# Sparse attention with a top-64 indexer: score products ahead of the weighing of values on TensorE, and their relu between the two exponents on ScalarE

## Chip, cores and metric

One core of one Trainium2 chip runs the whole layer. The metric is the device time of one execution in microseconds.

## The reference

A pre-norm transformer layer on x of 4 x 1024 x 128 floats: `x += attention(layernorm(x))`, then `x += ffn(layernorm(x))`. The attention has 16 heads of 8 channels with rotary positions. Each row may look only at the 64 keys that an indexer picks:

```
dots = einsum('bthd,bsd->bths', iq, ik)          # 4 index heads of 64 channels
index_scores = sum(relu(dots) * iw[..., None], axis=2)
masked_scores = where(causal, -1e9, index_scores)
top_idx = top_k(masked_scores, 64)               # per row
logits = einsum('bhtd,bhsd->bhts', Q, K) / sqrt(8) + (0 if picked else -1e30)
out = einsum('bhts,bhsd->bhtd', softmax(logits), V) @ wo.T
```

The feed-forward part is 128 to 512 with gelu and back to 128.

## The kernel before

The program has three stages. The first (to about 197 us) projects all four batches and scores and selects batch 0. The second (about 197 to 677 us, `attend_all`) attends batch b and, in batches 0 to 2, scores and selects batch b + 1 (and part of b + 2) beside it. The third finishes the feed-forward part. Only the second stage is touched.

**Attention of a batch** is 48 steps (`STEPS`): 4 head groups of 4 heads, 2 halves of 512 query rows, and in a half g the key tiles j = 0 to 4g + 3. Keys lie on partitions, query rows on the free axis. A step's width is 512 columns, and 384, 256, 128 on the last three key tiles of each half, where the causal corner cuts it. So the widths of a head group are 512, 384, 256, 128 (half 0) and 512 five times, 384, 256, 128 (half 1). Steps 3, 11, 15, 23, 27, 35, 39 and 47 end a group (`GROUP_END`).

For step k the four engines do this:
- TensorE, `logits` (L1174): two halves p, each of two heads, in a pair of PSUM banks of its own (`pair_banks`, two pairs). Each half is 4 quarter products with the selection's mask (L1188) and 4 quarter products of keys and queries (L1192). A half waits at L1186 until the exponent of the same half of the step before has read its bank pair. The last product signals `s_sc`.
- ScalarE, `exponents` (L1316): for each half wait for `s_sc`, then one exponential over 2 heads (L1321), which signals `s_p`. The result goes into `probs`, a ring of 3.
- TensorE, `weigh` (L1197): waits for both exponents of its step and sums values in `ps_o` (L1208, 4 products side by side).
- At a group's end ScalarE copies `ps_o` out (`copy_out`, L1328), TensorE turns it one step later (`turn_out`, L1225) and VectorE divides by the sum (`normalise`, L1436 and L1439).

**Score products** (`Selection.dots`, L268) make the index scores of the next batch: a chunk is one query tile by up to 512 keys for two index heads. All chunks use one pair of PSUM banks, `dots_ps`, so a chunk waits until the relu of the chunk before has read it. ScalarE takes the relu (`keep_positive`, L279) into `relu`, a ring of two chunks. GpSimd multiplies by the weights and adds (`combine`, L322 to L327), and frees the ring. VectorE finds 8 maxima at a time and strikes them out, 8 rounds (`select`, L348 and L351); it never reads PSUM for this. The chunks are laid out over the steps by `chunks_of(b, k)`:
- batch 0: steps 0 to 10 have at least one each (four in step 3, two in steps 1 and 6), then 13, 15, 16, 17, 19, 20, 21, 23;
- batches 1 and 2: steps 0, 1, 4 (two small ones), 5, 6, 8, 9, 10, 13, 15, 17, 18, 19, 21, 24;
- batches 0 and 1 hold besides the first 8 chunks of batch b + 2: steps 31, 32 (two), 34, 36, 39, 41, 43.

The order on each engine is written out by hand. TensorE's in a batch (L1241 to L1258): logits of step k + 1, in steps 0 and 1 a first `turn_selection` (which turns the chosen mask, L1139), the weighing of step k, a second `turn_selection`, `turn_out`, then the score products of the step. ScalarE's (L1337 to L1349): both exponents of step k + 1, `take_turned` (copies a turned mask, L1334), `copy_out`, then the relus of the step. The turns form a chain: each waits until the one before it has been copied, by VectorE and ScalarE in turn.

SyncE loads the queries and keys of the head group after next when the logits of a head group are done (`load_head_group`), and in head group 2 the index operands `idx` of batch b + 2 (`next_index`), which the chunk in step 31 needs.

The last batch has no score products and an order of its own (`last_batch`).

Of the kernel before, what the change touches and what calls it, by code (L numbers as in the profile page):

```python
# [43 lines left out]
NSTEP, NCHUNK, NPAIR = len(STEPS), len(CHUNKS), 2 * len(STEPS)  # L44
# [48 lines left out]
def turned_blocks(v):  # L93

    g = int(v >= 2)
    return [(j, max(4 * g, j), 4 * g + 4) for j in (2 * v - 4 * g, 2 * v - 4 * g + 1)]
# [69 lines left out]
def chunks_of(b, k):  # L166


    if b == 0:
        out = [(1, c) for c in [*FIRST_AT.get(k, []), *CHUNKS_AT[k]]]  # L170
    else:
        out = [(b + 1, c) for c in BEHIND_AT[k]]
    if b + 2 < B:
        out += [(b + 2, c) for c in AHEAD_AT[k]]
    return out
# [816 lines left out]
def attend_all(nc, t, ident, identb, sel, v_all, q_op, k_op, bound, s_qk, rows, ffn, front):  # L992


    with ExitStack() as ctx:
# [33 lines left out]
        def wait_turned(eng, b, v):  # L1029

            eng.wait_ge(s_hid[v % 2], NTURN // 2 * b + v // 2 + 1)
# [93 lines left out]
        def _(pe):  # L1125
            def turn_selection(b, v, normalised):


                pe.wait_ge(s_sel, TILES * b + (TILES // 2 if v < 2 else TILES))

                pe.wait_ge(s_norm, normalised)
                if v:
                    wait_turned(pe, b, v - 1)
                else:
                    pe.wait_ge(s_hid[1], NTURN // 2 * b)
                at = 0
                for j, lo, hi in turned_blocks(v):
                    for i in range(lo, hi):
                        last = nc.tensor.transpose(turn_bank[:, at:at + P], hidden[:, i, P * j:P * (j + 1)], identb[:])  # L1139
                        at += P  # L1140
                last.then_inc(s_turned, 1)
# [99 lines left out]
            def batch(b, maxima):  # L1241
                begin(b, 0, maxima)
                for k in range(NSTEP):

                    if k + 1 < NSTEP:
                        begin(b, k + 1, maxima)
                    if k in TURNS:
                        turn_selection(b, TURNS[k][0], NGRP * b)
                    weigh(b, k)
                    if k in TURNS:  # L1250
                        turn_selection(b, TURNS[k][1], NGRP * b)
                    if k - 1 in GROUP_END:
                        turn_out(b, GROUP_END.index(k - 1))
                    for n, c in chunks_of(b, k):
                        sel.dots(pe, n, c)
                    if k in NEXT_TURNS:
                        turn_selection(b + 1, NEXT_TURNS[k], NGRP * b + NGRP - 1)
                turn_out(b, NGRP - 1, True)  # L1258
# [54 lines left out]

        @block.scalar
        def _(act):
            def exponents(b, k, banks=2):  # L1316
                t0, wd = span(k)
                act.wait_ge(s_pv, NSTEP * b + max(k - PB + 1, 0))
                for p in range(2):
                    act.wait_ge(s_sc, NPAIR * b + 2 * k + p + 1)  # L1320
                    nc.scalar.activation(probs[:, k % PB, 2 * p:2 * p + 2, 0:wd],  # L1321
                                         pair_banks[(2 * k + p) % banks][:, :, 0:wd],
                                         ACT.Exp, scale=LOGIT_SCALE).then_inc(s_p, 1)

            def copy_out(b, n):
                act.wait_ge(s_pv, NSTEP * b + GROUP_END[n] + 1)
                act.wait_ge(s_ot, NGRP * b + max(n - 1, 0))
                nc.scalar.copy(out_t[:, n % 2], ps_o[:]).then_inc(s_oc, 1)  # L1328

            def take_turned(b, v):  # L1330

                act.wait_ge(s_turned, NTURN * b + v + 1)
                for dst, src in turned(v):
                    last = nc.scalar.copy(dst, src)  # L1334
                last.then_inc(s_hid[1], 1)

            def batch(b):  # L1337
                exponents(b, 0)
                for k in range(NSTEP):
                    if k + 1 < NSTEP:  # L1340
                        exponents(b, k + 1)
                    if k in TURNS:
                        take_turned(b, TURNS[k][1])
                    if k in GROUP_END:
                        copy_out(b, GROUP_END.index(k))
                    for n, c in chunks_of(b, k):
                        sel.keep_positive(act, n, c)
                    if NEXT_TURNS.get(k) == 1:
                        take_turned(b + 1, 1)  # L1349

            take_turned(0, 1)
            for b in range(B - 1):
                batch(b)
            exponents(B - 1, 0, 3)
            exponents(B - 1, 1, 3)
            for k in range(NSTEP):
                if k + 2 < NSTEP:
                    exponents(B - 1, k + 2, 3)
                if k in TURNS:
                    take_turned(B - 1, TURNS[k][1])  # L1360
                if k in GROUP_END:
                    copy_out(B - 1, GROUP_END.index(k))
# [365 lines left out]
```

## Time and profile before

| | us |
|---|---|
| median of 3 runs | 745.3 (742.4 to 745.48) |
| the profiled execution, its own time | 747.15 |
| its span in the profile | 745.4 |
| mean granted clock of TensorE | 0.926 of full speed |

The span runs from the first to the last instruction. `ps_s` is the logits' PSUM, `probs` their exponents, `dots_ps` the score products, `relu` their positive part, `ps_o` the weighed values. PEld is the loading of weights into TensorE, which overlaps its products. In a timeline the number in brackets is the time that the engine sat idle before the line, with what ended it; equal instructions in a row are merged (x4), and the second number is then the time from the first's start to the last's end. PEclk is the granted clock as a share of 2.4 GHz.

### The profile page before, as it was taken

The numbers are of one execution on the slowest core, as the hardware profiler recorded it, in microseconds if no ns is written. First come the engines' busy times: TensorE is split into PE (matmuls) and PEld (weight loads), VectorE is DVE, ScalarE is ACT, GpSimd is POOL, SyncE is SP. The second block draws the span as 40 slices with busy tenths as digits, with TensorE's granted clock in tenths as the row PEclk, the third lists the DMA queues.
The fourth block names the chain that finished last, engine by engine and source line by source line (L and its number), as shares of the span: only waits on it lengthen the run. The fifth ranks groups of instructions, "written<-read, shape, count | busy, mean of one in ns | idle before, by whom it ended". The sixth has DMA issues, their size and how long they took to land. (4 is left out here: it accounts for less than half of the span.)

```text
span 745.4 us, 15875 instructions
## 1 busy us (share of the span) xinstructions
PE 604.3 (81%) x6060; PEld 244.8 (33%) x6060; DVE 492.0 (66%) x1144; ACT 486.0 (65%) x746; POOL 324.6 (44%) x427
## 2 busy tenths in 40 slices
PE   4787788830478898998998898989998888987997
PEld 3333333310222222323222233222223333334775
DVE  4668776699348598786798976968995333432511
ACT  3576666611266687777887877887887776773342
POOL 2378767743279583564766445766200000000100
PEclk9988687975599999999999999999999999998999
DMA  7022124471000308303124423031135423000011
GB/s 206 1 85 85 43 91 124 139 238 43 3 1 2 86 16 140 99 15 76 41 47 99 107 52 87 1 87 45 42 86 103 96 67 94 23 28 6 29 43 42
DMA packets 30689, 50.70 MB, mean 68 GB/s; under 512 B 2928, under 2 KB 22416, under 8 KB 27536
## 3 DMA queue, kind: packets, MB, share of 16 engines
q1 hardware_dynamic: 30608, 49.63, 26.0%
q8 instruction: 50, 0.82, 0.4%
q14 instruction: 31, 0.25, 0.1%
HBM read 36.47 MB, written 13.11 MB: 67 GB/s over the span
## 5 line engine op out<-in xcount | busy, mean ns | idle before, releaser
L1321 ACT ACTIVATE probs<-ps_s 128x1024 f32<-128x1024 f32 (+3 forms) x352 | 268.4, 816 | 45.9 <-PE ps_s L1192 44.2
L351 DVE MATCH_REPLACE8 index<-best,index 128x256 f32<-128x256 f32 (+7 forms) x256 | 188.2, 743 | 0.0
L348 DVE MAX8 best<-index 128x8 f32<-128x256 f32 (+7 forms) x256 | 180.5, 747 | 11.5 <-DVEq L206 11.4
L1208 PE MATMUL ps_o<-probs,v_op 128*9 128x512 f32 (+3 forms) x1536 | 161.7, 494 | 5.3 <-ACT out_t L1328 4.8
L1188 PE MATMUL ps_s<-hidden_t,identb 64*64 64x512 bf16 (+3 forms) x1408 | 121.9, 344 | 31.0 <-ACT probs L1321 27.3
L268 PE MATMUL dots_ps<-idx 64*128 64x512 f32 (+3 forms) x384 | 94.2, 569 | 36.0 <-ACT relu L279 33.2
L1192 PE MATMUL ps_s<-q_op,k_op 51*64 51x512 bf16 (+3 forms) x1408 | 117.1, 329 | 0.3 <-issue 0.3
L327 POOL TENSOR_TENSOR index<-index,relu 128x512 f32<-128x512 f32 (+3 forms) x108 | 108.5, 1004 | 9.0
L279 ACT ACTIVATE relu<-dots_ps 128x1024 f32<-128x1024 f32 (+3 forms) x96 | 78.0, 813 | 49.5 <-PE dots_ps L268 35.0
L1188 PEld LDWEIGHTS ps_s<-hidden_t,identb 64*64 64x64 bf16 x1408 | 41.0, 106 | 147.8 <-ACT probs L1321 88.2
L324 POOL TENSOR_SCALAR relu<-relu,iw_cur 128x512 f32<-128x512 f32 (+3 forms) x108 | 64.5, 597 | 43.9 <-POOLq L206 43.7
L968 POOL TENSOR_TENSOR rstdf<-varf,powerf 128x4 f32<-128x4 f32 x8 | 8.1, 1011 | 169.1 <-DVE varf L961 169.1
L780 PE MATMUL psx<-xT,w 128*128 128x512 f32 x112 | 64.7, 716 | 2.5 <-ACT kept L653 2.3
L268 PEld LDWEIGHTS dots_ps<-idx 64*128 64x128 f32 x384 | 30.6, 195 | 86.9 <-ACT relu L279 55.3
L322 POOL TENSOR_SCALAR index<-relu,iw_cur 128x512 f32<-128x512 f32 (+3 forms) x36 | 21.2, 589 | 69.5 <-POOLq L206 69.5
L1436 DVE RECIPROCAL recip<-ps_t 128x16 f32<-128x16 f32 x32 | 8.2, 255 | 61.8 <-PE ps_t L1225 61.7
L1139 PE MATMUL ps_t<-identb,hidden 128*128 128x128 bf16 x144 | 13.4, 236 | 39.6 <-DVE ps_o L1486 37.4
L1607 ACT ACTIVATE h<-psf,b 128x512 f32<-128x512 f32 x32 | 22.0, 688 | 35.9 <-PE psf L1571 35.2
L1192 PEld LDWEIGHTS ps_s<-q_op,k_op 51*64 51x64 bf16 x1408 | 42.1, 108 | 7.4 <-issue 1.3
L1208 PEld LDWEIGHTS ps_o<-probs,v_op 128*9 128x9 f32 x1536 | 22.9, 88 | 64.7 <-issue 41.4
L660 ACT CAST parts<-rot 128x512 bf16<-128x512 f32 x16 | 9.9, 618 | 47.6 <-POOL rot L738 47.6
L780 PEld LDWEIGHTS psx<-xT,w 128*128 128x128 f32 x112 | 23.4, 228 | 35.1 <-issue 30.3
(106 smaller groups left out, 680.7 us busy)
## 6 DMA issues: line engine op xcount, KB each, us to landing
q_op<-q_parts SPq DMA_DIRECT2D x32, 192.0 KB
k_op<-k_parts SPq DMA_DIRECT2D x32, 192.0 KB
index_rows<-kept SPq DMA_DIRECT2D x6, 768.0 KB, 5.0
q_op<-q_parts SPq DMA_DIRECT2D x32, 128.0 KB
k_op<-k_parts SPq DMA_DIRECT2D x32, 128.0 KB
q_parts<-parts SPq DMA_DIRECT2D x8, 384.0 KB, 2.7
k_parts<-parts SPq DMA_DIRECT2D x8, 384.0 KB, 2.6
idx<-index_rows SPq DMA_DIRECT2D x6, 512.0 KB, 7.5
```

The costliest lines, as they stand in the source:

```text
L268: last = self.nc.tensor.matmul(self.dots_ps[:, e, 0:wd], self.idx[rows, d, P * i:P * (i + 1)], self.idx[rows, 2, c0:c0 + wd], start=True, ...
L279: self.nc.scalar.activation(self.relu[:, at:at + 2, 0:wd], self.dots_ps[:, :, 0:wd], ACT.Relu).then_inc(self.s_relu, 1)
L324: chain.link(nc.gpsimd.tensor_scalar(r, r, weight, 0.0, ALU.mult, ALU.add))
L327: last = nc.gpsimd.tensor_tensor(dst, dst, r, ALU.add)
L348: chain.mark(nc.vector.max(self.best[:, e], scores))
L351: chain.mark(nc.vector.match_replace(scores, self.best[:, e], scores, TAKEN))
L780: nc.tensor.matmul(ps[:, bank], w[:, COL[name]:COL[name] + P], xT[:, n % 3], start=True, stop=True).then_inc(s_mm[phase], 1)
L1188: nc.tensor.matmul(pair[out, e, 0:wd], identb[rows, rows], hidden_t[rows, j, t0:t0 + wd], start=True, stop=False)
L1192: last = nc.tensor.matmul(pair[out, e, 0:wd], k_op[part, r, 2 * p + e, P * j + rows.start:P * j + rows.stop], q_op[part, r, 2 * p + e, t0: ...
L1208: last = nc.tensor.matmul(ps_o[VW * hl:VW * hl + DK + 1, t0 - BANK * g:BANK], v_op[:, b % 2, j, HL * hg + hl, :], probs[:, k % PB, hl, 0:w ...
L1321: nc.scalar.activation(probs[:, k % PB, 2 * p:2 * p + 2, 0:wd], pair_banks[(2 * k + p) % banks][:, :, 0:wd], ACT.Exp, scale=LOGIT_SCALE).t ...
L1607: nc.scalar.activation(h[:, n % 2, m], ps[:, (NH * n + m) % RING], ACT.Gelu, bias=ffn.b1[:, m:m + 1]).then_inc(s_g, 1)
```

## The change

In `batch` on TensorE the score products of step k are issued directly behind the logits of step k + 1, and the weighing of step k, the second turn and `turn_out` come after them. On ScalarE `exponents` takes the halves that it should issue; the relus of step k now stand between the two exponents of step k + 1, and `take_turned` and `copy_out` behind the second. In the last step of a batch there are no exponents, and nothing but the place of the score products changes. The last batch is as it was.

```diff
--- before.py
+++ after.py
@@ -1246,13 +1246,13 @@
                         begin(b, k + 1, maxima)
                     if k in TURNS:
                         turn_selection(b, TURNS[k][0], NGRP * b)
+                    for n, c in chunks_of(b, k):
+                        sel.dots(pe, n, c)
                     weigh(b, k)
                     if k in TURNS:
                         turn_selection(b, TURNS[k][1], NGRP * b)
                     if k - 1 in GROUP_END:
                         turn_out(b, GROUP_END.index(k - 1))
-                    for n, c in chunks_of(b, k):
-                        sel.dots(pe, n, c)
                     if k in NEXT_TURNS:
                         turn_selection(b + 1, NEXT_TURNS[k], NGRP * b + NGRP - 1)
                 turn_out(b, NGRP - 1, True)
@@ -1313,10 +1313,10 @@
 
         @block.scalar
         def _(act):
-            def exponents(b, k, banks=2):
+            def exponents(b, k, banks=2, pairs=(0, 1)):
                 t0, wd = span(k)
                 act.wait_ge(s_pv, NSTEP * b + max(k - PB + 1, 0))
-                for p in range(2):
+                for p in pairs:
                     act.wait_ge(s_sc, NPAIR * b + 2 * k + p + 1)
                     nc.scalar.activation(probs[:, k % PB, 2 * p:2 * p + 2, 0:wd],
                                          pair_banks[(2 * k + p) % banks][:, :, 0:wd],
@@ -1338,13 +1338,15 @@
                 exponents(b, 0)
                 for k in range(NSTEP):
                     if k + 1 < NSTEP:
-                        exponents(b, k + 1)
+                        exponents(b, k + 1, pairs=(0,))
+                    for n, c in chunks_of(b, k):
+                        sel.keep_positive(act, n, c)
+                    if k + 1 < NSTEP:
+                        exponents(b, k + 1, pairs=(1,))
                     if k in TURNS:
                         take_turned(b, TURNS[k][1])
                     if k in GROUP_END:
                         copy_out(b, GROUP_END.index(k))
-                    for n, c in chunks_of(b, k):
-                        sel.keep_positive(act, n, c)
                     if NEXT_TURNS.get(k) == 1:
                         take_turned(b + 1, 1)
 
```

## Rows read from the trace of the kernel before

Times in a timeline are us from the span's start, then us of the line. L268 is the score product D, L1188 and L1192 are logits, L1208 is the weighing W, L1225 is turn_out, L279 the relu R, L1321 the exponents E, L322 the first of GpSimd's work on a chunk.

**Rows 1.** The page, busy us (share of the span) and instructions.

```profile
PE 604.3 (81%) x6060; PEld 244.8 (33%) x6060; DVE 492.0 (66%) x1144; ACT 486.0 (65%) x746; POOL 324.6 (44%) x427
```

**Rows 2.** Windows by stage: us, busy us of each engine, PEclk, DMA share, GB/s.

```profile
204.00:250.00 46.00, 36.72 (x370) 12.42 (x368) 24.97 (x90) 30.24 (x46) 39.53 (x61) 0.91 0.07 17
...
334.00:453.00 119.00, 106.52 (x1316) 34.47 (x1316) 99.29 (x223) 95.43 (x135) 68.55 (x96) 1.00 0.30 68
453.00:565.00 112.00, 100.66 (x1286) 32.26 (x1287) 96.12 (x219) 90.09 (x126) 47.88 (x62) 1.00 0.24 58
```

**Rows 3.** The waits: who waited for whom, us in total, times, longest.

```profile
PEld ps_s L1188 <- ACT probs L1321: 88.2, 135, 2.4
...
DVE recip L1436 <- PE ps_t L1225: 61.7, 21, 9.1
...
ACT relu L279 <- PE dots_ps L268: 35.0, 49, 2.3
```

**Rows 4.** VectorE in order of time at the end of batch 0: start, us, what.

```profile
338.57 0.76 DVE L1407 COPY hidden_t<-ps_t 128x512 bf16<-128x512 bf16 x2 [3.15 <-PE ps_t L1139]
```

**Rows 5.** TensorE in order of time, batch 1, steps 18 and 19.

```profile
386.38 1.13 PE L268 MATMUL dots_ps<-idx 64*128 64x512 f32 x4
387.44 0.41 PE L1188 MATMUL ps_s<-hidden_t,identb 64*64 64x512 bf16 x4
...
387.89 0.39 PE L1188 MATMUL ps_s<-hidden_t,identb 64*64 64x512 bf16 x4
...
388.43 1.05 PE L1208 MATMUL ps_o<-probs,v_op 128*9 128x512 f32 x8
389.41 1.13 PE L268 MATMUL dots_ps<-idx 64*128 64x512 f32 x4
```

**Rows 6.** ScalarE in order of time, the same stretch.

```profile
387.55 1.03 ACT L279 ACTIVATE relu<-dots_ps 128x1024 f32<-128x1024 f32 x1 [0.39 <-PE dots_ps L268]
388.47 1.93 ACT L1321 ACTIVATE probs<-ps_s 128x1024 f32<-128x1024 f32 x2
```

**Rows 7.** Groups by shape: the exponents, busy us, mean ns of one.

```profile
L1321 ACT ACTIVATE probs<-ps_s 128x1024 f32<-128x1024 f32 x176 | 171.3, 1029 | 29.8 <-PE ps_s L1192 29.3
...
L1321 ACT ACTIVATE probs<-ps_s 128x512 f32<-128x512 f32 x56 | 31.6, 602 | 5.0 <-PE ps_s L1192 4.8
```

**Rows 8.** TensorE in order of time, batch 1, step 10, narrow logits.

```profile
365.30 0.25 PE L1188 MATMUL ps_s<-hidden_t,identb 64*64 64x128 bf16 x4
...
365.44 0.23 PE L1188 MATMUL ps_s<-hidden_t,identb 64*64 64x128 bf16 x4
...
365.65 0.62 PE L1208 MATMUL ps_o<-probs,v_op 128*9 128x256 f32 x8
366.20 1.13 PE L268 MATMUL dots_ps<-idx 64*128 64x512 f32 x4
```

**Rows 9.** TensorE and ScalarE in order of time, batch 1, step 24.

```profile
400.97 0.66 PE L1225 MATMUL ps_t<-ident,out_t 128*128 128x128 f32 x4
...
401.56 1.13 PE L268 MATMUL dots_ps<-idx 64*128 64x512 f32 x4
...
402.73 1.02 ACT L279 ACTIVATE relu<-dots_ps 128x1024 f32<-128x1024 f32 x1 [1.37 <-PE dots_ps L268]
```

**Rows 10.** ScalarE in order of time, batch 1, step 1.

```profile
344.51 1.02 ACT L279 ACTIVATE relu<-dots_ps 128x1024 f32<-128x1024 f32 x1 [0.53 <-PE dots_ps L268]
```

**Rows 11.** TensorE in order of time, batch 0, step 31.

```profile
298.26 0.49 PE L268 MATMUL dots_ps<-idx 64*128 64x128 f32 x4 [2.45 <-DMA idx<-index_rows]
```

**Rows 12.** ScalarE and GpSimd in order of time, batch 0, steps 6 to 8.

```profile
235.97 0.38 ACT L279 ACTIVATE relu<-dots_ps 128x256 f32<-128x256 f32 x1 [3.67 <-POOL index L327]
...
238.06 1.04 ACT L279 ACTIVATE relu<-dots_ps 128x1024 f32<-128x1024 f32 x1
...
239.43 0.70 POOL L322 TENSOR_SCALAR index<-relu,iw_cur 128x512 f32<-128x512 f32 x1
```

**Rows 13.** Windows, batch 0, at its low clock.

```profile
249.00:253.00 4.00, 4.00 (x40) 1.49 (x36) 0.96 (x4) 1.98 (x4) 1.69 (x4) 0.57 0.51 98
```

## The prediction, made before the change was run

> **What bounds the kernel now.** I first read the busy shares: TensorE 604 us of 745, ScalarE 486 [rows 1]. No engine is full, so the bound has to be found by stage. The change acts only in batches 0, 1 and 2, between 201 and 565 us; the last batch and the feed-forward stage hold no score products. By stage [rows 2], in batches 1 (334 to 453 us) and 2 (to 565) the clock is 1.00, TensorE is busy 90% of the time and ScalarE 80%. Then I read the waits [rows 3]. The weight load of the next logits waits 88 us for exponents, the relu waits 35 us for its score product: these two engines take turns holding each other, and none of these waits is over 3 us. VectorE is no bound: it waits 62 us for turned outputs [rows 3], and at the end of batch 0 it has been done for 3.15 us when TensorE turns the selection [rows 4].
>
> Names: in step k TensorE issues the logits of step k+1 in two halves L0 and L1, the weighing W of step k, and a score product D where the plan has one. ScalarE issues the two exponents E0 and E1 of step k+1 and the relu R.
>
> The two timelines at full width [rows 5, 6] show the present period of a step with D. D starts at 386.38, L0 at 387.44, L1 at 387.89, W at 388.43, the next D at 389.41: D 1.06, L0 0.45, L1 0.54, W 0.98, together 3.03 us with no gap, so **TensorE sets it**. R starts 1.17 after D, and the exponents 0.92 after R. ScalarE is idle 0.39 us there. A step without D costs ScalarE 1.94 us and TensorE 1.97, about even.
>
> **The change.** It adds and removes nothing: no instruction, transfer or semaphore. D moves ahead of W, of turn_out and of the second turn_selection; R moves between E0 and E1, ahead of take_turned and copy_out. Two dependencies decide. L1 of the next step needs its bank freed by E1, and E1 now stands behind R. D stands behind L1. So a chain closes: D, R, E1, next L1, next D. Before, R was the last thing of its step and touched only E0, whose L0 had been issued after D.
>
> *Price of one link at full width.* D start to R start 1.17, R to E1 start 0.92 [rows 5, 6], E1 itself 1.03 [rows 7], its end to L1's start 0.05 (estimate: a product that ends at 387.51 releases its relu at 387.55 [rows 5, 6]), L1 0.54. Sum 3.71 against 3.03 now: **+0.68**, 0.70 in round numbers. TensorE fills the time behind D with W and L0 and then stands idle some 0.7 us. In general a link costs 0.06 + R + E1 - W - L0, of which, for 512 and 256 columns, E1 is 1.03 and 0.60 [rows 7], R the same as an exponent of as many elements (1.02 beside 1.03 [rows 6, 7]), W 0.98 and 0.55 and L0 0.45 and, at 128, 0.14 [rows 5, 8]. Other widths lie on the line between: E1 0.83 and 0.38, W 0.76 and 0.33, L0 0.35 and 0.25.
>
> *Price of a run of steps with D.* The first D of a run starts earlier by the W in front of it (and by turn_out, 0.59 us [rows 9], where the step before last ended a group). The last link leaves one more exponent, E1, behind R and ahead of E0: 0.97, 0.76, 0.53 or 0.31 by width. So a lone D at full width gains 0.98 and loses 0.97, **nothing**; it costs only where the next D follows in the next step.
>
> *Batch 1* has D in steps 0, 1, 4 to 6, 8 to 10, 13, 15, 17 to 19, 21, 24, and 31 to 43 with gaps. Links: 4 to 5 0.45 (the small D comes early, but its relu now waits for E0, 0.4), 5 to 6 0.70, 8 to 9 0.48, 9 to 10 0.57, 17 to 18 0.49, 18 to 19 0.70; sum 3.4. Ends of runs: 4 to 6 -0.58 (turn_out is passed), 8 to 10 -0.66, 13 -0.23, 21 -0.23, 24 -0.79 (now ScalarE idles 1.37 there [rows 9]), 17 to 19 nothing; 15 costs 0.35, since ScalarE has no idle time there to give; sum -2.1. Steps 0 and 1 hold the turns of the selection: R of step 1 starts at 344.51 now, with 0.53 us of idle time before it [rows 10]. With the new order take_turned of step 0 waits for E1 and for the third turn, and the fourth turn waits for it; counted through, the logits of step 4 come 0.65 late. That makes 1.9. Steps 31 to 43 come to 0.1: at 31 D waits for its index operands (2.45 us in batch 0 [rows 11]), and the wait now stands in front of W, +0.8; against that 34 -0.24, 36 -0.79 (turn_out), 39 +0.35. **Batch 1 +2.0, batch 2 +1.9** (nothing past 24).
>
> *Batch 0.* Up to 250 us GpSimd sets the pace (busy 39.5 of 46 us [rows 2]) and ScalarE waits for it inside R, 3.67 us at 235.97 [rows 12]. Behind that R now come E1 (0.97), L1, D: the R that starts at 238.06 would start at 239.05, so GpSimd takes its input up at 240.1 instead of 239.43 [rows 12], and by the same links the next one 1.6 us later. The stretch ends 1.7 us later. Then links 15 to 16 0.12 (turn_out was there already), 16 to 17 0.49, 19 to 20 0.80, 20 to 21 0.91, ends 0.3, steps 31 to 43 0.1. **Batch 0 +4.4.**
>
> Sum 8.3 us. Twice I walked a stretch instruction by instruction (steps 8 to 12 and 24 to 28 of batch 1), and each gave a few tenths less than the formula; I take **+7**. The profiled execution took 747.15 us beside a span of 745.4; the median of the runs is 745.3, which is 1.85 below it. 747.15 + 7 = 754.15, and on the median **752.3**.
>
> *What is costed at nothing.* The earlier D finds its bank free, since the R of the step before lies ahead of the E1 for which L1 waited. VectorE: its 3.15 us of slack at a batch's end cover the later turn_out; without them up to 1.8 us a batch more. SyncE's queue: the head-group loads, and the index loads behind them, start with the logits and move with them. The bounds: a link costs at least nothing, if E1 hides it, and at most a whole exponent, 0.97. There are 16 links (4, 6 and 6), counted at 9.1 in all; the lower bound takes those and 1.4 of GpSimd's stretch off, -2 for the whole, the upper adds 6.
>
> *The clock.* TensorE's granted clock is 1.00 throughout batch 1, though it is idle a tenth of the time there, and 0.57 from 249 to 253 us in batch 0 [rows 2, 13]. The links put in idle times of 0.7 us between some 3 us of work, like those that batch 1 has already, so the sum has no term for it. The Trainium skill, TensorE: Matmul & The Clock Gate, "A second HAM failure mode: psum-queue depth-cycling", says that small idle times between groups of matmuls, if they come often, make the clock go up and down. By the rows the change costs nothing there; by that rule the runs of links would be slower still.
>
> **The rivals.** *It comes out even* (0.25): the gains at the ends (turn_out passed, ScalarE's idle 0.4 to 1.4 us filled [rows 6, 9]) are as large as I count or larger, and the links cost half. 8.3 less half of 9.1, less 1 of GpSimd's, is +2 to +3, 748 on the median. The relu's 35 us of waiting [rows 3] speak for it, the full-width timeline against it. *Faster* (0.07): the chain does not close, because the E1 held back is not what L1 waits for last; then only the ends of runs count, -2 us, 743. It decides where W and L0 on TensorE (1.43) last as long as R and E1 behind D (2.1); the widths say no, only the turns could do it. *The clock drops* (0.06): 4 us at 0.57 [rows 13] cost 1.7 us; one such in each of the six runs of batches 1 and 2 gives +10 more, 762. Against it speaks the clock of 1.00 there. That the change does nothing of what it says is not open: each engine's order is what the code issues.
>
> **How the numbers follow.** A measurement of this kernel can tell about 0.5%, 3.7 us, from no change. The forecast case has 0.62, all of it above +3.7; with the clock rival, slower has 0.68. Even 0.25, faster 0.07. The range for 8 in 10 goes from +1 (most of the even case in it) to +13 (the links at their upper bound): 746 to 758.5. The forecast case alone: 749.5 to 756.
>
> **What would show it.** Right: the weight load's wait for exponents grows from 88 to about 100 us, the relu's 35 us shrink by some 5, in full-width runs D follows D by 3.7 instead of 3.03, the clock stays 1.00 in batches 1 and 2, each of these takes 2 us more, and batch 0 takes 4 more. Wrong: D to D stays 3.03 in a full-width run, or R waits longer than before, or the clock falls in batches 1 and 2, or what batch 0 loses until 250 us is made up by 334.

## The result and the profile after

The changed kernel takes **766.8 us** (median of 4, 764.8 to 769.2) where the kernel before takes 745.4: ratio 1.030, 95% interval 1.026 to 1.034. That is slower, as forecast, but by 21 us and not by 7, and outside the range of 746 to 758.5. The profiled execution took 769.17 us with a span of 767.4; the one of before, 747.15 with 745.4. I compare these two.

Busy shares first, from the page of the kernel after:

```profile
PE 614.7 (80%) x6060; PEld 242.3 (32%) x6060; DVE 488.3 (64%) x1144; ACT 489.3 (64%) x746; POOL 324.6 (42%) x427
```

The instructions are as many as in [rows 1]. TensorE is 10 us longer busy with the same products: part of them ran at a lower clock. Its waits, against [rows 3]:

```profile
PEld ps_s L1188 <- ACT probs L1321: 107.8, 154, 2.7
DVE recip L1438 <- PE ps_t L1225: 92.8, 24, 10.3
```

and, from the list of the costliest groups, the relu's:

```profile
L279 ACT ACTIVATE relu<-dots_ps 128x1024 f32<-128x1024 f32 (+3 forms) x96 | 77.8, 810 | 55.2 <-PE dots_ps L268 46.0
```

The logits' wait for exponents grew by 20 us, where I had said 12. The relu's wait grew as well, from 35 to 46, where I had said that it would shrink.

The stages, in windows from a batch's start to its last copy; the first window leaves out 2 us of batch 0, whose first logits start at 193.99 (us, busy us of each engine, PEclk, DMA share, GB/s), against [rows 2]:

```profile
196.00:339.70 143.70, 120.75 (x1328) 37.33 (x1328) 97.09 (x219) 100.63 (x142) 85.71 (x126) 0.93 0.21 45
339.70:469.40 129.70, 113.42 (x1316) 35.09 (x1316) 98.02 (x223) 96.13 (x135) 68.60 (x96) 0.95 0.28 62
469.40:586.20 116.80, 103.36 (x1284) 31.86 (x1284) 94.71 (x218) 91.00 (x126) 48.61 (x62) 0.99 0.24 56
```

The clock in batches 1 and 2 is 0.95 and 0.99 and no longer 1.00. To see where, I divide a batch at its eight copies of `ps_o` (L1328). The starts of these copies in the two traces give the us of each head group's half (the first number of batch 0 is counted from its first logits, at 196.64 before and 193.99 after, and goes to the copy of step 11; a batch's steps 0-3 are counted from the last copy of the batch before); "late" is the kernel with a later plan that the experiments come to:

```
steps        0-3  4-11  12-15 16-23 24-27 28-35 36-39 40-47
b0 before    51.97 (0-11) 10.24 20.78  7.59 20.56  8.36 17.36
b0 after     53.13 (0-11) 10.30 23.84  7.22 25.29  9.05 16.84
b1 before    15.01 21.59  8.73 20.52  8.79 18.51  8.36 17.36
b1 after     15.57 24.32  9.88 21.56  8.25 24.24  9.04 16.84
b2 before    15.01 21.60  8.73 20.52  8.78 15.73  7.23 14.20
b2 after     15.57 24.33  9.87 21.56  8.39 15.73  7.23 14.20
b1 late, before's order
             15.01 21.59  8.73 20.52  8.79 16.35  9.19 17.43
b1 late, changed order
             15.57 24.37  9.88 21.56  8.25 16.52  9.46 18.05
```

Batch 0 lost 8.8 us, batch 1 10.8, batch 2 5.1: 24.7 together. Of these, 10.5 are steps 28 to 35 of batches 0 and 1 (4.7 and 5.7). Two windows of these steps in batch 1, the idle stretch and what follows:

```profile
426.00:429.00 3.00, 0.86 (x16) 0.14 (x8) 3.00 (x5) 1.20 (x2) 0.00 (x0) 0.95 0.65 218
429.00:438.00 9.00, 8.40 (x58) 2.85 (x60) 9.00 (x13) 3.79 (x6) 4.15 (x11) 0.50 0.05 17
```

TensorE in order of time, at the turn from the one to the other:

```profile
429.12 0.80 PE L268 MATMUL dots_ps<-idx 64*128 64x128 f32 x4 [2.26 <-DMA idx<-index_rows]
429.85 1.89 PE L1208 MATMUL ps_o<-probs,v_op 128*9 128x512 f32 x8
```

ScalarE in order of time, the same stretch:

```profile
429.97 0.38 ACT L279 ACTIVATE relu<-dots_ps 128x256 f32<-128x256 f32 x1 [2.40 <-PE dots_ps L268]
430.25 1.02 ACT L1321 ACTIVATE probs<-ps_s 128x1024 f32<-128x1024 f32 x1
432.64 0.81 ACT L1321 ACTIVATE probs<-ps_s 128x768 f32<-128x768 f32 x1 [1.38 <-PE ps_s L1192]
```

This is step 31. D waits for its index operands, W, which is ready, stands behind it, and on ScalarE E1, which is ready too, stands behind the relu of that D. Both engines stand still. Then the clock is 0.50 for 9 us, and W takes 1.89 us against 1.05 [rows 5]. Before, the same wait (2.45 us in batch 0 [rows 11]) had W ahead of it and nothing of ScalarE's behind it but the next step, and the clock stayed up. The window behind that wait, before:

```profile
298.00:309.00 11.00, 9.34 (x136) 3.50 (x136) 9.99 (x15) 8.24 (x15) 7.23 (x16) 1.00 0.23 77
```

In batch 1 the wait was much shorter before. TensorE in order of time, before, batch 1, step 31:

```profile
417.13 0.49 PE L268 MATMUL dots_ps<-idx 64*128 64x128 f32 x4 [0.40 <-DMA idx<-index_rows]
```

The full-width link, where it runs at full clock, is what was computed. TensorE in order of time, batch 1, steps 5 and 6:

```profile
361.58 1.13 PE L268 MATMUL dots_ps<-idx 64*128 64x512 f32 x4
362.64 1.05 PE L1208 MATMUL ps_o<-probs,v_op 128*9 128x512 f32 x8
...
364.75 0.41 PE L1188 MATMUL ps_s<-hidden_t,identb 64*64 64x512 bf16 x4 [0.50 <-ACT probs L1321]
...
365.31 1.13 PE L268 MATMUL dots_ps<-idx 64*128 64x512 f32 x4
```

ScalarE in order of time, the same steps:

```profile
362.76 1.02 ACT L279 ACTIVATE relu<-dots_ps 128x1024 f32<-128x1024 f32 x1 [0.41 <-PE dots_ps L268]
363.68 1.93 ACT L1321 ACTIVATE probs<-ps_s 128x1024 f32<-128x1024 f32 x2
```

D follows D by **3.73 us** (forecast 3.71, before 3.03 [rows 5]), and L1 waits 0.50 us (forecast some 0.7) for the exponent that stands behind the relu.

### The profile page after: what moved, and what is told of

Read it like the earlier page. It is cut to its first block and busy times, and to the rows that moved or that the text cites. A ratio compares the mean times of both kernels' runs of the same rounds, so it can differ in the third digit from the quotient of the medians.

```text
span 767.4 us, 16016 instructions
## 1 busy us (share of the span) xinstructions
PE 614.7 (80%) x6060; PEld 242.3 (32%) x6060; DVE 488.3 (64%) x1144; ACT 489.3 (64%) x746; POOL 324.6 (42%) x427
## 5 line engine op out<-in xcount | busy, mean ns | idle before, releaser
L1321 ACT ACTIVATE probs<-ps_s 128x1024 f32<-128x1024 f32 (+3 forms) x352 | 274.1, 816 | 67.9 <-PE ps_s L1192 66.5
L1208 PE MATMUL ps_o<-probs,v_op 128*9 128x512 f32 (+3 forms) x1536 | 167.2, 508 | 5.3 <-ACT out_t L1328 4.8
L1188 PE MATMUL ps_s<-hidden_t,identb 64*64 64x512 bf16 (+3 forms) x1408 | 124.5, 348 | 40.0 <-ACT probs L1321 36.8
L268 PE MATMUL dots_ps<-idx 64*128 64x512 f32 (+3 forms) x384 | 97.4, 587 | 36.5 <-ACT relu L279 30.9
L1192 PE MATMUL ps_s<-q_op,k_op 51*64 51x512 bf16 (+3 forms) x1408 | 118.7, 331 | 0.9 <-issue 0.9
L279 ACT ACTIVATE relu<-dots_ps 128x1024 f32<-128x1024 f32 (+3 forms) x96 | 77.8, 810 | 55.2 <-PE dots_ps L268 46.0
L1188 PEld LDWEIGHTS ps_s<-hidden_t,identb 64*64 64x64 bf16 x1408 | 40.8, 106 | 167.7 <-ACT probs L1321 107.8
L780 PE MATMUL psx<-xT,w 128*128 128x512 f32 x112 | 63.1, 701 | 2.5 <-ACT kept L653 2.3
L268 PEld LDWEIGHTS dots_ps<-idx 64*128 64x128 f32 x384 | 32.2, 205 | 71.9 <-ACT relu L279 40.4
L322 POOL TENSOR_SCALAR index<-relu,iw_cur 128x512 f32<-128x512 f32 (+3 forms) x36 | 21.1, 586 | 71.8 <-POOLq L206 71.8
L1208 PEld LDWEIGHTS ps_o<-probs,v_op 128*9 128x9 f32 x1536 | 23.0, 89 | 83.1 <-issue 41.2
L1192 PEld LDWEIGHTS ps_s<-q_op,k_op 51*64 51x64 bf16 x1408 | 42.0, 108 | 6.3 <-issue 1.4
L1573 PE MATMUL psf<-idx,w 128*128 128x512 f32 x64 | 31.1, 623 | 3.6 <-PEq L995 3.6
```

The source lines that it names most:

```text
L268: last = self.nc.tensor.matmul(self.dots_ps[:, e, 0:wd], self.idx[rows, d, P * i:P * (i + 1)], self.idx[rows, 2, c0:c0 + wd], start=True, ...
L279: self.nc.scalar.activation(self.relu[:, at:at + 2, 0:wd], self.dots_ps[:, :, 0:wd], ACT.Relu).then_inc(self.s_relu, 1)
L780: nc.tensor.matmul(ps[:, bank], w[:, COL[name]:COL[name] + P], xT[:, n % 3], start=True, stop=True).then_inc(s_mm[phase], 1)
L1188: nc.tensor.matmul(pair[out, e, 0:wd], identb[rows, rows], hidden_t[rows, j, t0:t0 + wd], start=True, stop=False)
L1192: last = nc.tensor.matmul(pair[out, e, 0:wd], k_op[part, r, 2 * p + e, P * j + rows.start:P * j + rows.stop], q_op[part, r, 2 * p + e, t0: ...
L1208: last = nc.tensor.matmul(ps_o[VW * hl:VW * hl + DK + 1, t0 - BANK * g:BANK], v_op[:, b % 2, j, HL * hg + hl, :], probs[:, k % PB, hl, 0:w ...
```

## The experiments

Of each edit the first lines are shown; "..." stands for what is left out, which is the same condition turned round behind W and, where ScalarE's order is meant too, the same around its relus. The theory after the result: (1) the closed chain costs what the sum says; (2) the wait for index operands, moved ahead of ready work on both engines, costs 10 us, half of it through the clock. The rivals: the loss of steps 28 to 35 is TensorE's order alone, or the clock alone, or the links there. Where an edit says "ahead", the score products stand ahead of W on TensorE and the relus between the exponents on ScalarE, as in the change, else where they were.

**a1**: the changed kernel, in step 31 W ahead of D on TensorE alone.

```diff
-                    for n, c in chunks_of(b, k):
-                        sel.dots(pe, n, c)
+                    if k != 31:
+                        for n, c in chunks_of(b, k):
+                            sel.dots(pe, n, c)
                     weigh(b, k)
...
+                    if k == 31:
+                        for n, c in chunks_of(b, k):
+                            sel.dots(pe, n, c)
```

> The changed kernel, but in step 31 alone the weighing goes ahead of the score product again. Theory A: in step 31 the product waits for its index operands (2.3 to 3.3 us of idle TensorE in the profile after), the weighing that used to fill that time stands behind it, and the clock falls to 0.50 for some 9 us behind it; that costs 4.7 us in batch 0 and 5.7 in batch 1. Then this kernel is 9 to 10 us faster than the changed one, about 757. Rival B: the links of consecutive score products are dearer everywhere than the 0.7 us I gave them, and step 31 costs the 0.8 us I gave it: about 765.

768.3 us, ratio 1.031 (1.027 to 1.035): no gain. The profile shows why, on ScalarE in batch 0:

```profile
300.83 0.38 ACT L279 ACTIVATE relu<-dots_ps 128x256 f32<-128x256 f32 x1 [3.52 <-PE dots_ps L268]
301.12 1.02 ACT L1325 ACTIVATE probs<-ps_s 128x1024 f32<-128x1024 f32 x1
```

E1 still stands behind the relu, so the next L1 waits, and the clock fell again (steps 28 to 35: 24.46 and 23.28 us). That the loss is TensorE's order alone has fallen: the wait passes through ScalarE as well.

**a2**: the changed kernel with 11 more bf16 products of 512 columns into `dots_ps` ahead of the wait in step 31, work that is not the reference's, only to keep TensorE busy.

```diff
+                        if k == 31:
+                            pe.wait_ge(sel.s_relu, NCHUNK * n + c)
+                            for _ in range(11):
+                                nc.tensor.matmul(sel.dots_ps[:, 0, :], identb[:], hidden_t[:, 0, 0:BANK],
+                                                 start=True, stop=True)
                         sel.dots(pe, n, c)
```

> The changed kernel with 11 extra products of 128x512 bf16 (some 2.4 us at full clock, written into the free bank that the score product overwrites) ahead of the wait for the index operands in step 31. The wait stays, the idle time goes. Theory A1, most of the cost of step 31 is the clock: it stays at 1.00 in batch 1 from 426 to 438 us and this kernel is 5 to 8 us faster than the changed one, 759 to 762. Theory A2, most of the cost is the wait itself: no faster, 766 to 768. Rival B: no faster.

In the profile the steps from 28 to 35 took 21.58 and 21.87 us, 3.7 and 2.4 less than in the changed kernel, with all orders alike. TensorE in order of time, batch 0:

```profile
298.67 2.55 PE L1253 MATMUL dots_ps<-hidden_t,identb 128*128 128x512 bf16 x11
302.07 0.49 PE L268 MATMUL dots_ps<-idx 64*128 64x128 f32 x4 [0.85 <-DMA idx<-index_rows]
302.49 1.04 PE L1208 MATMUL ps_o<-probs,v_op 128*9 128x512 f32 x8
```

D waits for the load as before, but W takes 1.04 and not 1.89. By these two profiles about 6 of the 10.5 us are the clock's, and the rest is the standing still. They are a2's fastest execution (762.3) and the changed kernel's slowest (769.2), so this share is rather too high. The whole kernel took 765.2 us (762.3 to 774.1, ratio 1.026, 1.021 to 1.031), which does not confirm the 6 us: its runs lie far apart, and its median is only 1.6 under the change's.

**b1, b2**: the changed kernel with before's order on both engines in step 31, and in 31 and 32.

```diff
+                    if k != 31:                # b2: if k not in (31, 32)
                         for n, c in chunks_of(b, k):
...
```

> The changed kernel with the old order on both engines in step 31 alone. With TensorE's half alone put back there, ScalarE sat 3.5 us in front of the relu of step 31 with an exponent of step 32 behind it, and the steps 28 to 35 took 24.5 and 23.3 us instead of 20.6 and 18.5. Theory C: both engines must have work in front of the wait for the index operands. Then these steps come down to some 21.5 and 19.5, and the kernel is 6 to 8 us faster than the changed one, 758 to 761. Rival D: the two products of step 32, each waiting for the other's relu ahead of the weighing, do it; then no faster than 765.

> The changed kernel with the old order on both engines in steps 31 and 32. Theory C: 1 us better than with step 31 alone, some 757 to 759. Rival D: only now it falls, to 757 to 759. Rival B, the links are dear everywhere: 764 and more.

b1 took 760.4 us (755.9 to 765.2, 4 runs; ratio 1.022, 1.015 to 1.029), 6.4 less than the change by the medians. Its steps 28 to 35 took 19.65 and 19.81. b2, with still more of the old order, took 763.5 (760.2 to 770.3, 5 runs; ratio 1.022, 1.018 to 1.026) and not the 757 to 759 expected, and the same steps took 24.50 and 22.51. The window behind step 31 in batch 0, of b1:

```profile
298.00:308.00 10.00, 8.34 (x120) 3.04 (x120) 10.00 (x15) 6.88 (x12) 6.71 (x15) 1.00 0.20 58
```

The wait in b2, and the window behind it:

```profile
304.69 0.80 PE L268 MATMUL dots_ps<-idx 64*128 64x128 f32 x4 [2.52 <-DMA idx<-index_rows]
```

```profile
304.00:314.00 10.00, 8.83 (x76) 3.29 (x76) 10.00 (x15) 3.96 (x7) 4.30 (x11) 0.52 0.07 25
```

In b2 steps 31 and 32 have the order of the kernel before, the wait is 2.52 us against 2.45 [rows 11], and yet the clock fell. So the order decides whether both engines stand still; whether the clock falls behind the wait differs between executions. The two profiles are extremes, b1's fastest execution (755.9) and b2's slowest (770.3).

**b3**: the kernel before, steps 31 and 32 ahead.

```diff
+                    if k in (31, 32):
+                        for n, c in chunks_of(b, k):
+                            sel.keep_positive(act, n, c)
...
```

> The converse: the kernel before with the new order on both engines in steps 31 and 32 alone (three products each in batches 0 and 1). Theory C and D: 8 to 10 us slower than the kernel before, 753 to 756, with the granted clock at 0.50 for 8 us or more behind step 31 in batch 1. Rival B: within 2 us of the kernel before.

751.8 us (747.2 to 757.2, 9 runs), ratio 1.009 (1.006 to 1.013): these two steps alone lose about 7 us by the medians; I had expected 8 to 10 for them. The low clock of 8 us that I had expected in batch 1 is not in the profile: D waited 1.58 us there, the window from 416 to 426 has 1.00, and steps 28 to 35 took 19.82 us, 1.3 more than before. In batch 0 the wait was 3.76 us, the clock fell for 3.4 us and these steps took 23.28, 2.7 more. This profiled execution is a fast one of its kernel (748.4), so it shows less than the medians do.

**a3, a4**: each engine's half of the change alone. In a3 steps 0, 1 and 3 keep before's order on TensorE: a step with two chunks would have its second D wait for a relu that stands behind `take_turned` or `copy_out`, and these behind work that TensorE issues after that D. This is why the two halves belong together.

```diff
+                    if k not in (0, 1, 3):     # a3: TensorE; ScalarE as before
                         for n, c in chunks_of(b, k):
                             sel.dots(pe, n, c)
...
```

> TensorE's half of the change alone, from step 2 on and not in step 3; ScalarE's order is as before, so no exponent stands behind a relu and no link closes. Theory A: the wait in step 31 with its low clock stays (+10), the links go and turn_out is still passed (-0.6 at six places): 751 to 754. Rival B: close to the kernel before, 743 to 747.

> ScalarE's half of the change alone: the relu between the two exponents, TensorE in the order of before. Now the relu waits for a product that stands behind the weighing, so a link costs the 0.98 of W on top: 4.7 us from D to D instead of 3.03 in full-width runs, and a lone product costs the second exponent's delay, some 0.9. Both theories: 785 to 805; step 31 has no idle time in front of W and the clock drops only where links leave TensorE idle over 1.5 us. If the links are hidden it is below 770.

a3 took 754.8 us (1.011, 1.006 to 1.017), and D followed D by 3.03 us: with the relu behind both exponents the chain isn't closed. TensorE of a3, batch 1:

```profile
389.39 1.13 PE L268 MATMUL dots_ps<-idx 64*128 64x512 f32 x4
...
392.42 1.13 PE L268 MATMUL dots_ps<-idx 64*128 64x512 f32 x4
```

Steps 16 to 23 of batch 1 took 19.50 us, 1.0 less than before. It lost in steps 28 to 35 (25.75 and 23.58), again behind the wait. It also lost 2.1 us in steps 4 to 11 of batches 1 and 2 each (23.66 and 23.64 against 21.59 and 21.60), without any transfer. Step 4 has two chunks, and the second waits for the relu of the first, which in a3 stands behind two exponents, with W held behind it:

```profile
353.53 0.49 PE L268 MATMUL dots_ps<-idx 64*128 64x128 f32 x4 [1.55 <-ACT relu L279]
```

From 354 to 358 us the clock was 0.57. a4 took **818.0** us (1.097, 1.095 to 1.1), more than the 785 to 805 expected. TensorE of a4 in order of time, batch 1:

```profile
423.55 1.13 PE L268 MATMUL dots_ps<-idx 64*128 64x512 f32 x4
...
426.71 0.41 PE L1188 MATMUL ps_s<-hidden_t,identb 64*64 64x512 bf16 x4 [1.48 <-ACT probs L1321]
...
428.25 0.70 PE L268 MATMUL dots_ps<-idx 64*128 64x512 f32 x2
```

D follows D by 4.70 us, for now W stands in the chain as well. ScalarE's half is what costs; TensorE's half is, by itself, a gain in batches 1 and 2 in the steps from 12 on whose D waits for no transfer (1.0 in steps 16 to 23, 0.5 in 24 to 27), and a loss in step 4.

**d1**: the kernel before with only TensorE's half, from step 12 and not in 31 and 32.

```diff
+                    if k >= 12 and k not in (31, 32):
                         for n, c in chunks_of(b, k):
                             sel.dots(pe, n, c)
...
```

> A candidate: the kernel before, with TensorE's half of the change from step 12 on and not in steps 31 and 32; ScalarE as before. From the profile with TensorE's half alone, steps 16 to 23 take 19.5 instead of 20.5 us, steps 12 to 15, 24 to 27, 36 to 39 and 40 to 47 some 0.3 to 0.6 less each. Sum over batch 1 -2.7, batch 2 -1.9, batch 0 -1.5: 739 to 742. If what is won there is given back at VectorE's end of the batch: 744 to 746.

744.2 us (738.1 to 749.2, 10 runs), ratio 0.999 (0.996 to 1.003): not the 739 to 742 expected. The profile has what I counted on (steps 16 to 23 1.0 less, 24 to 27 0.5, 40 to 47 0.6), but steps 28 to 35 of batch 0 took 23.28 us at a low clock from about 296 to 303 us. Step 31 has before's order in d1 and its D waited 2.70 us. That takes back 2.7 us of what this execution gained elsewhere; over all runs, which lie 11 us apart, no gain is left.

**e1, e2, e3**: take the wait away. The plan lays the 8 early chunks over the steps from a share of 0.66 of a batch on; at 0.72 they begin in step 33, when their operands have landed. e1 is the changed kernel, e2 the kernel before, e3 has TensorE's half from step 12.

```diff
-AHEAD_AT = laid_out(AHEAD, 0.66, 0.97)
+AHEAD_AT = laid_out(AHEAD, 0.72, 0.97)
```

> The changed kernel, with the first products of batch b + 2 laid out from step 33 on instead of 31 (one number of the plan), so that the index operands have landed before TensorE asks for them. Theory E: what the change costs above its links is the wait for these operands, which the new order puts in front of the weighing and of the second exponent, and the low clock behind it; then steps 28 to 35 take 20.6 us or less in batch 0 and 19 or less in batch 1, and the kernel is 8 to 10 us faster than the changed one, 757 to 759. Rival B: the links alone make it 764 or more.

> The kernel before with the same later plan. Theory E: it loses its waits of 2.45 and 0.4 us: 742 to 744. If the later products only push work to the batch's end: 745 to 748.

> Candidate: TensorE's half of the change from step 12 on, ScalarE as before, and the later plan for the index operands. Theory E: no wait for the operands and no low clock behind it, and in batches 1 and 2 the 0.3 to 1 us per group that the earlier product saved: 737 to 740, under the kernel before by 0.7 to 1%. If the clock's falls come from elsewhere: 742 to 745.

| | us (range) | ratio to before |
|---|---|---|
| e1, changed order | 756.6 (754.6 to 760.2) | 1.014 (1.011 to 1.018) |
| e2, before's order | 738.4 (736.5 to 743.0) | 0.989 (0.986 to 0.991) |
| e3, TensorE's half | 736.0 (734.7 to 740.3) | 0.987 (0.984 to 0.990) |

All three came out lower than I had expected. Of the 7.9 us that e2 gains by the medians its profile shows 4.6 inside the batches.

Steps 28 to 35 take 16.5 us in e1 and 16.35 in e2: with the wait gone, the change loses 0.2 there and not 5. In e3, where D of step 33 stands ahead of W, batch 0 still has a wait:

```profile
299.60 0.49 PE L268 MATMUL dots_ps<-idx 64*128 64x128 f32 x4 [1.80 <-DMA idx<-index_rows]
```

The clock was 0.51 from 301 to 304 us behind it, and steps 28 to 35 took 19.68 us; in batch 1, without a wait, 16.35. But the change costs **18.2 us** between the medians of e1 and e2, so the wait was not all of it. In the profiles the batches account for 16.8 of these (7.2, 6.1 and 3.5), 1.6 of it a low clock at step 4 of batch 1. The rest of the 18.2 may be chance: e2's four executions lie between 736.5 and 743.0, and the profiled one is the slowest.

**e4**: the kernel before, lone steps ahead that the formula of the runs' ends called gains.

```diff
+                    if k in (13, 24, 36, 41, 43):
...
```

> The kernel before with the new order on both engines in steps 13, 24, 36, 41 and 43 alone, which have no product in the step before or behind. My formula for a lone step: W (and turn_out) gained, one exponent lost; 13 -0.23 three times, 24 and 36 -0.79 each twice: sum -3.9, 741 to 743. If every relu in front of an exponent costs, as the rival has it, also where no product follows: 748 or more.

745.9 us, ratio 0.999 (0.998 to 1.001): even, where 741 to 743 was expected. Steps 12 to 15 took 0.15 us more (forecast for step 13: 0.23 less), steps 24 to 27 0.4 to 0.5 less (forecast 0.79), 36 to 39 0.3 less. Part of the gain was lost again: steps 28 to 35 of batch 1 took 0.7 more, where the D of step 31 waited 1.11 us for its operands and not 0.40.

**f1 to f4**: e2's plan, with the new order in steps 15 and 23, in the links 17 to 19, in steps 0 to 11, and from 12 on.

```diff
+                    if k in (15, 23):          # f2: (17, 18, 19); f3: k < 12; f4: k >= 12
...
```

> The kernel before with the later plan (waits for the index operands gone), and the new order on both engines in steps 15 and 23 alone, which end a group. The prediction gave such a step +0.35. Theory F: it is about 1 us in step 15 (the copy of the group's output now stands behind a relu and an exponent, and the next weighing waits for the copy): in batches 1 and 2 steps 12 to 23 take 30.2 us instead of 29.25 by the copies of the group's outputs. Theory of the prediction: 29.6.

> The same base with the new order in steps 17, 18 and 19 alone: two links and one run end. The link formula gives 0.49 + 0.70 + 0, 1.2 us in batches 1 and 2: steps 16 to 23 take 21.7 us instead of 20.52, and D follows D by 3.7 us from step 18 to 19. Rival: the links are dearer, 22.5 and more.

> The same base with the new order in steps 0 to 11 alone. The profiles of the changed kernel with the later plan gave +3.5 us up to 250 us in batch 0, and +0.56 and +1.2 in steps 0 to 3 and 4 to 11 of batches 1 and 2, with 1.5 more where the clock falls in step 4: 6 to 9 us over the base of 738.4, 745 to 747. The prediction's terms for these steps: 1.7 + 1.6 + 1.6, 743.

> The same base with the new order from step 12 on alone. From the same profiles: batch 0 +3.7, batch 1 +2.9, batch 2 +1.8: 8.4 over the base, 746 to 748. The prediction's terms for these steps: 2.3 + 0.4 + 0.3 = 3, 741. If f3 and f4 together make the 18 us between the two kernels with the later plan, no cost is left that has no place.

f1 and f2 have one execution each (746.35 and 748.02 us), so the whole times give no verdict. By the profile, against e2, f1 adds 0.54 us to each of batches 1 and 2 (steps 12 to 15 1.01 more, 16 to 23 0.47 less), and 2.4 to batch 0, where 23 holds a chunk too. Steps 12 to 23 of batches 1 and 2 together took 29.79 us, against 29.25 in e2; my new reckoning of 30.2 was further off than the prediction's 29.6. ScalarE at step 15 of f1:

```profile
377.17 0.81 ACT L279 ACTIVATE relu<-dots_ps 128x768 f32<-128x768 f32 x1 [0.20 <-PE dots_ps L268]
377.88 1.02 ACT L1325 ACTIVATE probs<-ps_s 128x1024 f32<-128x1024 f32 x1
378.78 0.59 ACT L1332 COPY out_t<-ps_o 128x512 f32<-128x512 f32 x1
```

and TensorE:

```profile
378.95 0.41 PE L1188 MATMUL ps_s<-hidden_t,identb 64*64 64x512 bf16 x4 [0.93 <-ACT probs L1325]
379.50 1.05 PE L1208 MATMUL ps_o<-probs,v_op 128*9 128x512 f32 x8
```

I had expected the next W to wait for `copy_out`, which now stands behind relu and E1. It does not: the copy ends at 379.37, and W starts 0.55 us behind L1, as in e2 (0.56). What waits is L1, 0.93 us, for the E1 behind the relu. Steps 12 to 15 seem longer by 1.01 also because the copy that ends them stands later in its step. f2 adds 1.36 to steps 16 to 23 of batches 1 and 2 each (forecast 0.49 + 0.70 = 1.19); its batch 1 has besides 1.16 of low clock in steps 0 to 3, where its order is that of e2.

The medians: f3 746.3 (742.5 to 749.3, 10 runs; ratio 1.000, 0.997 to 1.003) and f4 748.6 (747.5 to 753.9, 8 runs; ratio 1.007, 1.003 to 1.010), 8.0 and 10.2 above e2. Together they make the 18.2 between e1 and e2, so the cost adds up, as far as medians that scatter this much can tell. The profiles' batches give less, 5.6 for f3 (2.1, 1.8 and 1.7, leaving out 1.2 of low clock) and 8.6 for f4 (4.1, 2.7, 1.8), 14.2 of the 15.2 that e1's give at full clock.

**f5**: the best of each: the later plan, and TensorE's half from step 12, without steps 33 and 34.

```diff
-AHEAD_AT = laid_out(AHEAD, 0.66, 0.97)
+AHEAD_AT = laid_out(AHEAD, 0.72, 0.97)
...
+                    if k >= 12 and k not in (33, 34):
                         for n, c in chunks_of(b, k):
                             sel.dots(pe, n, c)
...
```

> Candidate: the kernel before with the later plan, TensorE's half of the change from step 12 on except in steps 33 and 34, where the first products after the new index operands lie; ScalarE as before. In the candidate without that exception the steps 28 to 35 of batch 0 took 19.7 us and 16.35 without any early product, with the clock low behind the wait. If the wait that is moved ahead of the weighing is the cause there as well, this one is 1 to 3 us faster than that candidate, 733 to 735; if the clock falls by chance, no difference, 736.

**734.3 us** (732.4 to 736.2, 5 runs), ratio 0.984 (0.981 to 0.986): faster than both kernels; from e3 it does not differ clearly (0.987, 0.984 to 0.990). No D waits for index operands, and steps 28 to 35 of batch 0 took 16.36 us against e3's 19.68. The logits' wait for exponents:

```profile
PEld ps_s L1188 <- ACT probs L1325: 81.6, 122, 2.4
```

81.6 us against 88.2 [rows 3] and 107.8.

## Why the prediction was right in sign and wrong in size

By its own steps, from the profiles; the 24.7 us inside the batches against the 8.3 of the sum:

| term | forecast | measured |
|---|---|---|
| batch 0, steps 0 to 27 | 4.3 | 3.9 |
| batch 1, steps 0 to 27, at full clock | 1.9 | 3.4 |
| batch 2, the same | 1.9 | 3.6 |
| low clock at step 4, batches 1 and 2 | 0 | 3.0 |
| steps 28 to 35, batches 0 and 1 (31 +0.8, 34 -0.24 each) | 1.1 | 10.5 |
| steps 36 to 47, batches 0 and 1 (36 -0.79, 39 +0.35 each) | -0.9 | 0.3 |

The 3.0 is twice the difference between the 24.3 us of steps 4 to 11 and the 22.79 that the same code took in a1, b1 and b2. The measured numbers are those of one profile of each kernel, for the changed one its slowest execution.

**The step that failed** is the one on step 31: "the wait now stands in front of W, +0.8". It saw the wait move on TensorE and took for its price what W had hidden of it. It did not follow the wait over to ScalarE, where the relu of the late D now stands ahead of E1, though the chain D, R, E1, L1 was the prediction's own; at 31 it had to be summed with D late by some 2 us. Nor did the wait keep its length: in batch 1 it was 0.40 us before and 2.26 after, where moving D ahead of W accounts for 0.98. What the runs showed in place of +0.8: steps 28 to 35 lost 4.7 and 5.7 us, of which a2 gives 3.7 and 2.4 to the clock. a1 shows that the path through ScalarE alone keeps the loss; b1, with before's order on both engines in step 31, has 19.65 and 19.81 us there, but b2 has 24.50 and 22.51 with a low clock, and by the medians they are 6.4 and 3.2 under the change; e1 shows that with the wait gone the loss there is 0.2 us.

**The clock term of zero failed** with it. "The clock drops" was a rival with 0.06, and its 762 was the nearest of all; but it was placed in each of the three runs of links of batches 1 and 2, and there the clock fell only at the start of the first, at step 4; the steady links, with their idle times of 0.50, kept 1.00 (361 to 369 and 387 to 399 us). The larger part fell behind the wait for a transfer. The Trainium skill, TensorE: Matmul & The Clock Gate, "HAM oscillation — how this bites in real kernels", describes a kernel in which TensorE waits some 3 to 5 us for a DMA between groups of products, the clock drops, and the next group starts cold. The trace agrees in kind, with a shorter wait: idle 2.26 us at a DMA, then 0.50. But 2.45 us before [rows 11] was followed by 1.00. The section on small idle times that the prediction cites from the same page of the Trainium skill did not come true in the steady links (1.00); what fell at step 4 may be of its kind, which no run shows.

**Mis-sized** were the ends of the runs. For 13, 15, 21 and 24 in a batch the forecast was -0.9, and with the links 17 to 19 +0.3; measured was +1.65 in batch 1 and +1.8 in batch 2. Step 13 cost 0.15 instead of gaining 0.23, 15 cost 0.54 and not 0.35, 24 gained 0.4 to 0.5 and not 0.79; that leaves 0.13 for 21, by difference. The formula took it that D, earlier by W, moves all behind it earlier. But behind a lone D the second half of the next logits waits for E1 itself, TensorE in the changed kernel behind steps 13 and 15:

```profile
385.07 0.25 PE L1188 MATMUL ps_s<-hidden_t,identb 64*64 64x128 bf16 x4 [0.61 <-ACT probs L1321]
...
389.60 0.41 PE L1188 MATMUL ps_s<-hidden_t,identb 64*64 64x512 bf16 x4 [0.93 <-ACT probs L1321]
```

**Right**: the sign; the mechanism of the link and its price (3.73 for 3.71; links 17 to 19 1.36 for 1.19); the turns in steps 0 to 3 (0.56 for 0.65); batch 0 up to step 27 (3.9 for 4.3). Both rivals that took the chain for open or half hidden (743 and 748) are refuted by D to D in a full-width run and by the time. That VectorE is no bound is right too: its wait for turned outputs grew from 62 to 93 us. **Wrong** among the signs was that the relu's wait would shrink. It takes part in the wait for late Ds, 2.40 us in step 31 of batch 1; but it also grew with the later plan, where no D waits for operands, from 31.3 us in e2 to 39.2 in e1.

**Open**: without the wait the change costs 18.2 us by the medians and 15.2 by the profiles at full clock; that the rest is low clock at changing places is argued from the places seen, not shown. How much the wait adds to the change is open too: 21.4 us with it and 18.2 without leave 3.2 by the medians, b1 and b3 give some 6.5, and the profiles 7.9 (24.7 less 16.8). All of these lie above the 1.1 us that the forecast had for steps 28 to 35, but the 3.2, from medians that scatter by more, not clearly.

## What to carry to other kernels

Do not move an instruction that may wait for a transfer ahead of work that is ready, and follow its consumers onto the other engines: what stands behind them is held too. When a consumer is put between two halves of other work, look for the loop that this closes and sum it: the half that moves a producer up (TensorE's here) may be a gain in places where the other half (ScalarE's) is the loss. A lone item in such a loop is not priced by the shift of its start; walk through the step behind it.

## What the runs showed of the hardware

The clock could fall behind a single wait of TensorE for a transfer, in a stretch that is otherwise about 90% busy, and stay at 0.50 for 3 to 10 us though work went on at once. The waits behind which it fell were 1.80 us (e3), 1.82 and 2.71 (a1), 1.94 and 2.52 (b2), 2.03 (a4), 2.26 and 3.31 (the changed kernel), 2.70 (d1), 2.81 and 3.84 (a3) and 3.76 (b3). It did not fall behind 1.56 and 1.71 (b1) and 1.58 (b3), and not behind 2.45 (before) and 2.42 (e4) either. So the length of the wait alone does not decide it.

Nor does the order of the work. In the changed kernel and in a2, TensorE runs the same instructions into step 4 of batch 1 with the same idle times (0.50, 0.20, 0.63), and the second D there is, in the changed kernel:

```profile
357.08 0.80 PE L268 MATMUL dots_ps<-idx 64*128 64x128 f32 x4 [0.63 <-ACT relu L279]
```

and in a2:

```profile
355.99 0.49 PE L268 MATMUL dots_ps<-idx 64*128 64x128 f32 x4 [0.63 <-ACT relu L279]
```

Steps 4 to 11 then took 24.32 and 22.80 us. It also fell for 3.4 us in the first steps of batch 1 in f2 (0.57 from 335 to 339 us) and not in e2, with the same order there. One profile of each kernel is therefore good to some 2 us in such a place. The whole times scatter too: over the 8 to 10 executions of each, b3 and d1, with a wait for a transfer in the middle, by 10 and 11 us, f3 and f4, without it, by 7 and 6; but e4, with it, by only 4.
